# The factor of the normalised h by an addition and a power on POOL, for each sequence, in place of a logarithm and an exponential on ScalarE

## The chip, the cores and the metric

The kernel runs on one core of one Trainium2 chip. The metric is the device time of one execution in microseconds. Its engines are named in the profile as PE (TensorE), ACT (ScalarE), DVE (VectorE), POOL (GpSimd) and SP (SyncE, which issues the DMAs).

## The reference, cut to what matters

Sixteen sequences of 512 tokens with 128 features go through a layernorm, a state space mixer and a feed-forward part, and the result is gated by a quantised branch. The change touches the second root mean square norm, the one of h, whose result hn feeds the feed-forward part:

```python
def _rmsnorm(x, w):
    v = jnp.mean(x * x, axis=-1, keepdims=True)
    return x * jax.lax.rsqrt(v + EPS) * w        # EPS = 1e-06

h = x + _mixer(_rmsnorm(x, norm1_w), ...)
hn = _rmsnorm(h, norm2_w)
ffn = jax.nn.silu(hn @ gate_w.T) * (hn @ up_w.T) @ down_w.T
return h + ffn
```

## The kernel before

The sixteen sequences are taken in eight pairs (BP = 2). A pair has T = 1024 tokens, held as NT = 8 tiles of 128 tokens, CB = 4 to a sequence. Each engine has its own program, written out by hand, that goes through the stages k = -1 to 7: in stage k the pair k (current) is finished while pair k + 1 (next) is prepared and pair k + 2 is normalised. Stages -1 and 0 and the last three are written out, the others run as a loop of two. Engines meet through semaphores alone: a wait stands in front of an instruction, and what is behind it in the same engine's program waits as well. The order inside a stage is the order of the calls in each engine's `stage` function.

Around the change, in a stage with a current and a next pair:

- VectorE adds the mixer's output to xn and gets h, `add_mixer` (L1054), once for each sequence of the pair. Between the two stand the products of the queries (L1162, L1165). Behind them come the two products hn = h x factor, `rms_normalise_h` (L1073), and then `convolve` (L1007), three taps on each of the two halves of u.
- ScalarE copies the decays (`evacuate_decays`, L773 and L777), takes the squares of h with their sums over the features in `hst[:, 0]` (`squares`, L737: four tiles of the first sequence, then, behind the copy of kc (L784), four of the second), and turns the sums into factors in `hst[:, 1]` (`norm_of_h`, L742 and L744): a logarithm of sum/128 + 1e-6, and an exponential with the factor -0.5. It then copies the queries (`evacuate_qc`, L791), applies the last tap of u (`last_tap`, L796), copies the transposed hn (`evacuate_hnT`, L748) and loads the table of silu (L899).
- The functions that ScalarE runs come from table sets, and a load stands in its program wherever the set changes: L813 (logarithm and exponential), L859 (arctangent and sine), L876 (logarithm and exponential once more, for the factors of h) and L899 (silu).
- POOL makes the differences of the decays (L304 to L315) early in the stage and then waits for kc, to compute ke (L325), the queries' own part (L330) and its blocks (L335, L338); later the gate's scale and bias (L343, L345) and the output (L353, L355). The layernorm's factors are already made on POOL, by powers of -0.5 on 128x8 (`norm_factors`, L280 and L289).
- TensorE projects the next pair's u (L365), transposes hn (`normalised_to_features`, L531), projects the second half of u, and goes through the gate and up matmuls (L516).

The last stage has no next pair. There ScalarE makes the factors of each sequence by itself, right behind its squares, with a table load ahead of them (L865), and hn of the first sequence stands ahead of the second `add_mixer` on VectorE.

Of the kernel before, what the change touches and what calls it, by code (L numbers as in the profile page):

```python
# [68 lines left out]
def build(nc, x, w_in, w_rep, w_gu, w_out, w_down, w_q, cols, rows, out):  # L69
# [3 lines left out]
    with ExitStack() as ctx:  # L73
# [6 lines left out]
        def sems(names):  # L80
# [18 lines left out]
        mhalf = sb("mhalf", [P, NT])  # L99
        eps = sb("eps", [P, 2, NT])  # L100
        turn = sb("turn", [P, 1])
# [81 lines left out]
        (keT_mm, keT_ready, g_mm, gs_ready, within_mm, ku_mm, state, o_mm, skip_added, yg_ready, out_mm, h_ready,  # L183
         h_sq, h_ln, h_rstd, hn_ready, hnT_mm, hnT_ready, gu_mm, gsilu, ff_ready, down_mm,
         gq_mm, g_scaled, g_wscaled, g_bias, g_ready, s_ready, sg_done, res_ready) = sems(
            "keT_mm keT_ready g_mm gs_ready within_mm ku_mm state o_mm skip_added yg_ready out_mm h_ready "
            "h_sq h_ln h_rstd hn_ready hnT_mm hnT_ready gu_mm gsilu ff_ready down_mm "
            "gq_mm g_scaled g_wscaled g_bias g_ready s_ready sg_done res_ready")
# [5 lines left out]
        LATER = SEM_DMA * len(later_loads)  # L194
        POOL_SET_FIRST = 6

# [68 lines left out]
        def _(pool):  # L265
# [3 lines left out]
            nc.gpsimd.memset(eps[:, 0, :], 1e-5).then_inc(pool_set, 1)  # L269
            nc.gpsimd.memset(eps[:, 1, :], 1e-6).then_inc(pool_set, 1)  # L270
            nc.gpsimd.memset(tiny[:], 1e-6).then_inc(pool_set, 1)
            nc.gpsimd.memset(quarter[:], TWO_PI / 4).then_inc(pool_set, 1)
# [17 lines left out]

            pool.wait_ge(pool_set, 3)
            norm_factors(0)

            def stage(k, par):
# [3 lines left out]
                if has_next(k):  # L298
# [18 lines left out]
                    if not has_cur(k):  # L317
                        norm_factors(k + 2)

                    blocks = "p c (k t) -> p c k t"  # L320
                    pool.wait_ge(rt_ready, n + 1)
# [391 lines left out]
        def _(act):  # L713
# [24 lines left out]

            def norm_of_h(k, js, n_sq, count):

                act.wait_ge(h_sq, NT * k + n_sq)
                A(hst[:, 1, js], hst[:, 0, js], ACT.Ln, scale=1.0 / P, bias=tiny[:]).then_inc(h_ln, 1)  # L742
                act.wait_ge(h_ln, count)
                A(hst[:, 1, js], hst[:, 1, js], ACT.Exp, scale=-0.5).then_inc(h_rstd, 1)  # L744

            def evacuate_hnT(k, W, b):
# [72 lines left out]
            def stage(k, par):  # L819
# [37 lines left out]
                if has_n:  # L857
# [4 lines left out]
                    if not cur:  # L862
                        last_tap(n, 1, nxt)
                if not has_n:
                    act.preload_act_table_set("natural_log_exp_and_others")  # L865
                if has_n:
                    act.wait_ge(frac, n + 1)
                    reused(act, q_parts, n)
                    A(trig[:, 0], th[:], ACT.Sin, scale=TWO_PI).then_inc(sin_ready, 1)

                    if cur:
                        A(rk[:], th[:], ACT.Abs).then_inc(fabs, 1)
                    act.wait_ge(fabs, n + 1)
                    A(trig[:, 1], rk[:], ACT.Sin, scale=-TWO_PI, bias=quarter[:]).then_inc(cos_ready, 1)
                    if cur:
                        act.preload_act_table_set("natural_log_exp_and_others")  # L876
                    evacuate_decays(n)
                if cur:
                    squares(k, 0)
                if cur and not has_n:  # L880
                    norm_of_h(k, slice(0, CB), CB, k + 1)
                    evacuate_hnT(k, X[:], 0)
                    squares(k, 1)
                    norm_of_h(k, slice(CB, NT), NT, k + 2)
                    evacuate_hnT(k, X[:], 1)
                if has_n:
                    evacuate_kc(n)
                if cur and has_n:
                    squares(k, 1)
                    norm_of_h(k, slice(0, NT), NT, k + 1)  # L890
                if has_n:
# [61 lines left out]
        def _(dve):  # L953
# [108 lines left out]
            def scale_later_weights():  # L1062
                dve.wait_ge(later_in, LATER)
                V.tensor_scalar(wgu[:], wgu[:], c(C_N2), None, ALU.mult).then_inc(scaled_later, 1)
                dve.wait_ge(alog_set, 1)
                V.tensor_tensor(selc[:], row[:, R_SELC:R_SELC + 2, :].rearrange("p r (j m) -> p (r j) m", m=HL),
                                row[:, R_ALOG, 0:HL].unsqueeze(1).broadcast_to([P, 4, HL]),
                                ALU.mult).then_inc(scaled_later, 1)

            def rms_normalise_h(b):  # L1070

# [32 lines left out]
            def stage(k, par):  # L1104
# [103 lines left out]
                if not has_n:  # L1208
                    dve.wait_ge(h_rstd, k + 1)
                    rms_normalise_h(0)  # L1210
                    add_mixer(k, par, 1)
                    dve.wait_ge(h_rstd, k + 2)
                    rms_normalise_h(1)
                if cur and has_n:
                    key_steps()
                    keys(W2)
                    add_mixer(k, par, 0)
                    queries(W2)
                    add_mixer(k, par, 1)
                    dve.wait_ge(h_rstd, k + 1)  # L1220
                    rms_normalise_h(0)
                    rms_normalise_h(1)
                    convolve(n, nxt, 0, W1)
                    convolve(n, nxt, 1, W2)
# [103 lines left out]
```

## Time and profile before

| | |
|---|---|
| median of 3 runs | 531.99 us (530.52 to 533.13) |
| the profiled execution | 530.97 us |
| its span, first to last instruction | 529.1 us |
| busy share of the span: PE, DVE, ACT, POOL | 86%, 75%, 62%, 42% |
| table loads of ScalarE, us each | 1.28 |
| granted TensorE clock, mean | 0.94 |

An engine that is busy for most of the span need not set the end; the chain of waits, followed back from the last instruction, tells which engine's work came last at each point. The seven stages with a current and a next pair take some 60 us each, and the rows below are from the third of them, from 181 to 240 us, unless their label says otherwise.

### The profile page before, as it was taken

Reading aid. Unit: us, or ns where it says so; the run is one execution under the profiler, and the core shown is the slowest. Engines: PE = TensorE matmul, PEld = TensorE weight load, DVE = VectorE, ACT = ScalarE, POOL = GpSimd, SP = SyncE. Lnnn points to the kernel's source line nnn. Section 1 sums busy time; section 2 is a strip of 40 time slices with the busy share of each in tenths; the row PEclk is TensorE's granted clock in tenths of the full one; section 3 lists DMA queues with packets and bytes.
Section 4 is the critical chain, followed back from the end, with each engine's and each line's share of the span. In section 5 each row is a group of like instructions: output and inputs, shape, how many; then the busy total and the mean of one; then the engine's idle time right before and its main releaser. Section 6 shows DMA issues by size and latency. Waiting matters only on the chain.

```text
span 529.1 us, 12577 instructions
## 1 busy us (share of the span) xinstructions
PE 455.0 (86%) x5120; PEld 294.5 (56%) x5120; DVE 395.7 (75%) x659; ACT 329.1 (62%) x591; POOL 221.1 (42%) x202
## 2 busy tenths in 40 slices
PE   0738699999889979996999997999799999999795
PEld 0324385467634766455764586446673487448644
DVE  6799798888778787884588787798887589734622
ACT  2675576775586756774457775677558766861261
POOL 4066332438162561537206373425806351634006
PEclk9957889999899999998599998999989999999899
DMA  6000200012001020012000120010200020001101
GB/s 205 27 0 0 81 4 1 1 41 84 1 1 40 22 62 1 1 41 84 2 1 0 41 71 13 0 31 11 82 1 0 2 64 20 1 1 38 47 0 40
DMA packets 26438, 15.39 MB, mean 29 GB/s; under 512 B 1040, under 2 KB 25872, under 8 KB 26384
## 3 DMA queue, kind: packets, MB, share of 16 engines
q1 hardware_dynamic: 26384, 14.60, 9.4%
q8 instruction: 43, 0.70, 0.6%
q14 instruction: 11, 0.09, 0.1%
HBM read 10.40 MB, written 4.19 MB: 28 GB/s over the span
## 4 chain that ended last, share of the span: by engine, by line
PE 48%; DVE 27%; POOL 8%; issue 8%; ACT 6%; DMA 2%; POOLq 0%; DVEq 0%; ACTq 0%
DVE u L1007 10%; PE W L516 9%; PE W L539 8%; PE W L365 7%; PE W L478 4%; PE W L450 3%; PE Y L499 3%; PE W L395 3%; PE W L432 2%; DVE qq L1165 2%; DVE u L1036 2%; DMA xa<-in_x 2%; DVE u L1046 2%; POOL st L280 2%; DVE xn L971 2%
## 5 line engine op out<-in xcount | busy, mean ns | idle before, releaser
L516 PE MATMUL W<-hnT,wgu 128*128 128x512 f32 (+1 forms) x192 | 89.7, 604 | 8.9 <-DVE u L1007 6.7
L1007 DVE SCALAR_TENSOR_TENSOR u<-W,col,u 128x1018 f32<-128x1018 f32 (+2 forms) x48 | 60.8, 1278 | 9.8 <-ACT u L796 8.6
L516 PEld LDWEIGHTS W<-hnT,wgu 128*128 128x128 f32 (+1 forms) x192 | 32.8, 180 | 58.5 <-issue 31.6
L325 POOL TENSOR_TENSOR ke<-kc,rt 128x1024 f32<-128x1024 f32 x8 | 15.7, 1967 | 117.1 <-ACT kc L784 89.0
L365 PE MATMUL W<-xrT,win 128*128 128x512 f32 x128 | 62.3, 601 | 0.2 <-DVE u L1007 0.2
L343 POOL TENSOR_TENSOR g<-g,row 128x1024 f32<-128x1024 f32 x8 | 18.9, 2360 | 95.1 <-ACT g L756 95.1
L1018 DVE TENSOR_TENSOR gs<-W,row 128x1024 f32<-128x1024 f32 x32 | 39.0, 1220 | 19.3 <-PE W L450 19.2
L539 PEld LDWEIGHTS W<-wd,ff 128*128 128x128 f32 (+1 forms) x384 | 44.0, 191 | 8.7 <-issue 7.0
L539 PE MATMUL W<-wd,ff 128*128 128x128 f32 (+1 forms) x384 | 46.8, 278 | 1.4 <-ACT sz L825 1.3
L478 PE MATMUL W<-gs,uT 128*64 128x128 f32 x512 | 40.6, 308 | 2.7 <-DVE u L1036 2.6
L1113 DVE TENSOR_TENSOR ff<-sg,W 128x1024 f32<-128x1024 f32 (+1 forms) x23 | 28.0, 1217 | 16.9 <-ACT sg L905 13.4
L353 POOL TENSOR_TENSOR g<-g,h 128x512 f32<-128x512 f32 x16 | 20.4, 1278 | 46.1 <-DVE h L1060 46.1
L450 PE MATMUL W<-qcb,kc 32*32 32x64 f32 (+3 forms) x2048 | 37.5, 247 | 1.8 <-issue 1.8
L478 PEld LDWEIGHTS W<-gs,uT 128*64 128x64 f32 x512 | 31.9, 154 | 7.6 <-issue 2.8
L450 PEld LDWEIGHTS W<-qcb,kc 32*32 32x32 f32 x2048 | 30.3, 109 | 9.9 <-issue 8.7
L905 ACT ACTIVATE sg<-W 128x1024 f32<-128x1024 f32 (+1 forms) x24 | 24.6, 1024 | 15.3 <-PE W L516 14.8
L365 PEld LDWEIGHTS W<-xrT,win 128*128 128x128 f32 x128 | 21.5, 192 | 20.5 <-issue 19.4
L737 ACT ACTIVATE hn<-h 128x128 f32<-128x128 f32 x64 | 18.9, 298 | 19.9 <-DVE h L1054 19.9
L1036 DVE SCALAR_TENSOR_TENSOR u<-u,col,W 128x512 f32<-128x512 f32 x32 | 22.4, 743 | 4.6 <-PE W L491 4.6
L1046 DVE TENSOR_TENSOR u<-u,sz 128x512 f32<-128x512 f32 x32 | 25.3, 831 | 0.0
L335 POOL TENSOR_TENSOR qcb<-q,rt 128x768 f32<-128x768 f32 (+2 forms) x24 | 24.8, 1062 | 0.9 <-POOL q L330 0.6
L971 DVE TENSOR_SCALAR xn<-xa,mv,st 128x128 f32<-128x128 f32 x64 | 24.1, 442 | 0.6 <-POOL st L280 0.6
(153 smaller groups left out, 1001.6 us busy)
## 6 DMA issues: line engine op xcount, KB each, us to landing
xa<-in_x SPq DMA_DIRECT2D x8, 512.0 KB, 3.8
xf<-in_x SPq DMA_DIRECT2D x8, 512.0 KB, 4.5
out<-res SPq DMA_DIRECT2D x16, 256.0 KB, 2.4
row<-in_rows SPq DMA_DIRECT2D x1, 576.0 KB, 4.9
row<-in_rows SPq DMA_DIRECT2D x1, 384.0 KB, 4.3
wgu<-in_w_gu SPq DMA_DIRECT2D x1, 352.0 KB, 5.1
win<-in_w_in SPq DMA_DIRECT2D x1, 272.0 KB, 4.3
wd<-in_w_down SPq DMA_DIRECT2D x1, 192.0 KB, 5.7
```

Source lines behind the costliest of these rows:

```text
L335: TT(qc[:, :, i, SUB * (i + 1):].rearrange(blocks, t=SUB), q0b[:, :, i + 1:, :], later.unsqueeze(3).broadcast_to([P, NT, NSUB - 1 - i, SUB ...
L365: return mm(W[:, SEQ * b:SEQ * b + SEQ], w, xrT[:, par, b, TAPS - 1:], start=True, stop=True)
L450: last[e] = mm(W[s0:s0 + SUB, SEQ * e + P * j + s0:SEQ * e + P * j + P], kc[r, CB * b + j, s0:s0 + SUB], qc[r, CB * b + j, i, s0:], start= ...
L478: i_ = mm(W0[DH * e:DH * e + DH, SEQ * c_ + P * j:SEQ * c_ + P * j + P], uT[:, CB * b + j, DH * hh:DH * hh + DH], gs[:, hh, P * j:P * j + ...
L516: return mm(W[0:w, SEQ * b:SEQ * b + SEQ], wgu[:, which, P * f:P * f + w], hnT[:, SEQ * b:SEQ * b + SEQ], start=True, stop=True)
L539: i_ = mm(W0[:, P * j:P * j + P], ff[0:w, f, P * j:P * j + P], wd[0:w, f, :], start=(f == 0), stop=(f == 2))
L971: V.tensor_scalar(xn[:, par, j, :], xa[:, j, :], mv[:, j, 0:1], st[:, 1, j:j + 1], ALU.subtract, ALU.mult).then_inc(xn_ready, 1)
L1007: V.scalar_tensor_tensor(uv, W[:].rearrange("p (b t) -> p b t", b=BP)[:, :, 0:SEQ - sh], c(C_CW + TAPS * c_ + i), uv, ALU.mult, ALU.add).t ...
L1018: V.tensor_tensor(gs[:, 2 * c_:2 * c_ + 2, :].rearrange("p e (c t) -> p (e c) t", t=P), chunks((W1, W2)[c_][:]), mask2, ALU.mult).then_inc ...
L1036: V.scalar_tensor_tensor(u[:, par, c_, tt], u[:, par, c_, tt], c(C_D + c_), W0[:, SEQ * c_:SEQ * c_ + SEQ], ALU.mult, ALU.add).then_inc(sk ...
L1046: V.tensor_tensor(u[:, par, c_, tt], u[:, par, c_, tt], sz[:, c_, tt], ALU.mult).then_inc(yg_ready, 1)
L1113: V.tensor_tensor(ff[0:w, f, :], sg[0:w, :], (W1, W0, W0)[f][0:w, :], ALU.mult).then_inc(ff_ready, 1)
```

## The change

The eighth table load (L865) and the seven of L876 are gone, as are the logarithm and the exponential. POOL adds 128 x 1e-6 to the sums of squares and raises them to -0.5, for each sequence by itself; the missing factor, the root of 128, goes into the gate and up weights when they are scaled in the setup. VectorE waits for each sequence's factors by itself. On POOL the new operations stand behind the differences of the decays and ahead of ke.

```diff
-        eps = sb("eps", [P, 2, NT])
+        eps = sb("eps", [P, 3, NT])
...
+            nc.gpsimd.memset(eps[:, 2, :], P * 1e-6).then_inc(pool_set, 1)
...
+            def factors_of_h(k, b):
+                js = slice(CB * b, CB * b + CB)
+                pool.wait_ge(h_sq, NT * k + CB * b + CB)
+                TT(hst[:, 1, js], hst[:, 0, js], eps[:, 2, js], ALU.add).then_inc(h_eps, 1)
+                pool.wait_ge(h_eps, 2 * k + b + 1)
+                TT(hst[:, 1, js], hst[:, 1, js], mhalf[:, js], ALU.pow).then_inc(h_rstd, 1)
...
                     if not has_cur(k):
                         norm_factors(k + 2)
 
+                if has_cur(k):
+                    for b in range(BP):
+                        factors_of_h(k, b)
+                if has_next(k):
                     blocks = "p c (k t) -> p c k t"
                     pool.wait_ge(rt_ready, n + 1)
                     pool.wait_ge(kc_ready, n + 1)
...
-            def norm_of_h(k, js, n_sq, count):
-
-                act.wait_ge(h_sq, NT * k + n_sq)
-                A(hst[:, 1, js], hst[:, 0, js], ACT.Ln, scale=1.0 / P, bias=tiny[:]).then_inc(h_ln, 1)
-                act.wait_ge(h_ln, count)
-                A(hst[:, 1, js], hst[:, 1, js], ACT.Exp, scale=-0.5).then_inc(h_rstd, 1)
...
-                if not has_n:
-                    act.preload_act_table_set("natural_log_exp_and_others")
...
-                    if cur:
-                        act.preload_act_table_set("natural_log_exp_and_others")
                     evacuate_decays(n)
                 if cur:
                     squares(k, 0)
                 if cur and not has_n:
-                    norm_of_h(k, slice(0, CB), CB, k + 1)
                     evacuate_hnT(k, X[:], 0)
                     squares(k, 1)
-                    norm_of_h(k, slice(CB, NT), NT, k + 2)
                     evacuate_hnT(k, X[:], 1)
...
                 if cur and has_n:
                     squares(k, 1)
-                    norm_of_h(k, slice(0, NT), NT, k + 1)
...
-                V.tensor_scalar(wgu[:], wgu[:], c(C_N2), None, ALU.mult).then_inc(scaled_later, 1)
+                V.tensor_scalar(wgu[:], wgu[:], c(C_N2), float(np.sqrt(P)), ALU.mult, ALU.mult).then_inc(scaled_later, 1)
...
-            def rms_normalise_h(b):
+            def rms_normalise_h(k, b):
+
+                dve.wait_ge(h_rstd, 2 * k + b + 1)
...
-                    dve.wait_ge(h_rstd, k + 1)
-                    rms_normalise_h(0)
-                    rms_normalise_h(1)
+                    rms_normalise_h(k, 0)
+                    rms_normalise_h(k, 1)
```

POOL's order in a stage with both pairs, before; rx are the differences of the decays, q is q0, the queries' own part:

```order
L315 TENSOR_SCALAR rx<-rx 128x4x16
L325 TENSOR_TENSOR ke<-kc,rt 128x1024 [waits keT_mm,kc_ready,rt_ready]
L330 TENSOR_TENSOR q<-qcb,rt 128x1024 [waits o_mm,qd_ready]
L335 TENSOR_TENSOR qcb<-q,rt 128x8x96 [waits g_mm,qa_ready]
L335 TENSOR_TENSOR qcb<-q,rt 128x8x64
```

And with the change:

```order
L325 TENSOR_SCALAR rx<-rx 128x4x16
L297 TENSOR_TENSOR hst<-hst,eps 128x4 [waits h_sq]
L299 TENSOR_TENSOR hst<-hst,mhalf 128x4 [waits h_eps]
L297 TENSOR_TENSOR hst<-hst,eps 128x4 [waits h_sq]
L299 TENSOR_TENSOR hst<-hst,mhalf 128x4 [waits h_eps]
L339 TENSOR_TENSOR ke<-kc,rt 128x1024 [waits keT_mm,kc_ready,rt_ready]
L344 TENSOR_TENSOR q<-qcb,rt 128x1024 [waits o_mm,qd_ready]
```

ke is the same instruction, and now stands behind two waits for the squares of h.

ScalarE's order from the sine to the copy of the queries, before:

```order
L874 ACTIVATE trig<-rk,quarter 128x513 [waits fabs]
L876 ACT_TABLE_LOAD
L773 ACTIVATE rt<-X 128x192 [waits q0_ready,rx_mm]
L777 ACTIVATE rho<-rt 128x128x2 [waits state,rt_ready]
L737 ACTIVATE hn,hst<-h 128x128 [waits h_ready]
L737 ACTIVATE hn,hst<-h 128x128 x3
L784 ACTIVATE kc<-W 128x1024 [waits ke_ready,g_mm,kc_mm]
L737 ACTIVATE hn,hst<-h 128x128 [waits h_ready]
L737 ACTIVATE hn,hst<-h 128x128 x3
L742 ACTIVATE hst<-hst,tiny 128x8 [waits h_sq]
L744 ACTIVATE hst<-hst 128x8 [waits h_ln]
L791 ACTIVATE qcb<-W 128x32x32 [waits qa_ready,g_mm,qc_mm]
```

And with the change:

```order
L879 ACTIVATE trig<-rk,quarter 128x513 [waits fabs]
L780 ACTIVATE rt<-X 128x192 [waits q0_ready,rx_mm]
L784 ACTIVATE rho<-rt 128x128x2 [waits state,rt_ready]
L751 ACTIVATE hn,hst<-h 128x128 [waits h_ready]
L751 ACTIVATE hn,hst<-h 128x128 x3
L791 ACTIVATE kc<-W 128x1024 [waits ke_ready,g_mm,kc_mm]
L751 ACTIVATE hn,hst<-h 128x128 [waits h_ready]
L751 ACTIVATE hn,hst<-h 128x128 x3
L798 ACTIVATE qcb<-W 128x32x32 [waits qa_ready,g_mm,qc_mm]
```

The table load and the two functions on hst are out of the row, and nothing else has moved.

ScalarE's last stage with the change:

```order
L751 ACTIVATE hn,hst<-h 128x128 [waits h_ready]
L751 ACTIVATE hn,hst<-h 128x128 x3
L755 ACTIVATE hnT<-X 128x512 [waits hnT_mm]
L751 ACTIVATE hn,hst<-h 128x128 [waits h_ready]
L751 ACTIVATE hn,hst<-h 128x128 x3
L755 ACTIVATE hnT<-X 128x512 [waits hnT_mm]
L899 ACT_TABLE_LOAD
```

Its load of the silu set is still there, as before; the load ahead of the first squares is not.

## Rows read from the trace of the kernel before

**Rows 1.** The page's chain of waits, by line, whole span.
```profile
PE 48%; DVE 27%; POOL 8%; issue 8%; ACT 6%; DMA 2%; POOLq 0%; DVEq 0%; ACTq 0%
```
**Rows 2.** The chain in order of time, 207 to 222: start us, us, what.
```profile
207.31 1.23 DVE qq L1165
...
213.83 1.29 DVE u L1007
...
221.61 0.70 PE W L516
```
**Rows 3.** Timeline of ScalarE: start us, us, engine, line, operation, count, [idle before it <-releaser].
```profile
201.98 1.28 ACT L876 ACT_TABLE_LOAD   x1
...
206.72 0.31 ACT L737 ACTIVATE hn<-h 128x128 f32<-128x128 f32 x1 [2.65 <-DVE h L1054]
...
210.30 0.19 ACT L737 ACTIVATION_READ_ACCUMULATOR hn<-h 128x1 f32 x1
...
210.86 0.21 ACT L744 ACTIVATE hst<-hst 128x8 f32<-128x8 f32 x1
210.97 1.01 ACT L791 ACTIVATE qcb<-W 128x1024 f32<-128x1024 f32 x1
```
**Rows 4.** Timeline of VectorE.
```profile
211.10 1.57 DVE L1073 TENSOR_TENSOR hn<-h,hst 128x512 f32<-128x512 f32 x2 [1.96 <-ACT hst L744]
```
**Rows 5.** Timeline of TensorE.
```profile
212.33 1.05 PE L531 MATMUL W<-row,hn 128*128 128x128 f32 x8
...
217.79 4.51 PE L516 MATMUL W<-hnT,wgu 128*128 128x512 f32 x9 [0.98 <-DVE u L1007]
```
**Rows 6.** Timeline of POOL.
```profile
189.11 1.64 POOL L289 TENSOR_TENSOR st<-st,mhalf 128x8 f32<-128x8 f32 x1
190.72 1.07 POOL L304 TENSOR_TENSOR ekq<-big 128x512 f32<-128x512 f32 x1
...
209.55 1.97 POOL L325 TENSOR_TENSOR ke<-kc,rt 128x1024 f32<-128x1024 f32 x1 [14.71 <-ACT kc L784]
212.06 2.39 POOL L330 TENSOR_TENSOR q<-qcb,rt 128x1024 f32<-128x1024 f32 x1 [0.54 <-ACT qcb L791]
...
228.82 2.36 POOL L343 TENSOR_TENSOR g<-g,row 128x1024 f32<-128x1024 f32 x1 [9.55 <-ACT g L756]
```
**Rows 7.** Lines L278 and L280, all eight: duration ns min/median/max, first and last start.
```profile
L278 POOL TENSOR_TENSOR st<-mv,eps x8: 200/204/208, 7.0 to 373.2; 128x8 f32<-128x8 f32 x8
L280 POOL TENSOR_TENSOR st<-st,mhalf x8: 1637/1714/1796, 7.3 to 373.5; 128x8 f32<-128x8 f32 x8
```
**Rows 8.** Timeline of POOL, last stage.
```profile
523.81 1.26 POOL L353 TENSOR_TENSOR g<-g,h 128x512 f32<-128x512 f32 x1
...
525.15 1.26 POOL L355 TENSOR_TENSOR res<-g,xf 128x512 f32<-128x512 f32 x1
```
**Rows 9.** VectorE and POOL side by side: line L330, and four rows of timelines.
```profile
L330 POOL TENSOR_TENSOR q<-qcb,rt x8: 1906/2300/2392, 46.0 to 455.2; 128x1024 f32<-128x1024 f32 x8
211.10 0.97 DVE L1073 TENSOR_TENSOR hn<-h,hst 128x512 f32<-128x512 f32 x1 [1.96 <-ACT hst L744]
72.16 0.36 POOL L310 TENSOR_TENSOR rx<-big 128x64 f32<-128x64 f32 x1
72.17 0.90 DVE L1128 SCALAR_TENSOR_TENSOR sr<-dt,omega,sr 128x512 f32<-128x512 f32 x1
128.12 0.74 DVE L1128 SCALAR_TENSOR_TENSOR sr<-dt,omega,sr 128x512 f32<-128x512 f32 x1
```
**Rows 10.** Timeline of the last stage, all engines.
```profile
505.77 0.19 ACT L737 ACTIVATION_READ_ACCUMULATOR hn<-h 128x1 f32 x1
...
506.56 0.69 DVE L1073 TENSOR_TENSOR hn<-h,hst 128x512 f32<-128x512 f32 x1 [2.10 <-ACT hst L744]
...
507.53 0.60 PE L531 MATMUL X<-row,hn 128*128 128x128 f32 x4
```

More of the change, by code:

```diff
@@ L183, in build @@
         (keT_mm, keT_ready, g_mm, gs_ready, within_mm, ku_mm, state, o_mm, skip_added, yg_ready, out_mm, h_ready,
-         h_sq, h_ln, h_rstd, hn_ready, hnT_mm, hnT_ready, gu_mm, gsilu, ff_ready, down_mm,
+         h_sq, h_eps, h_rstd, hn_ready, hnT_mm, hnT_ready, gu_mm, gsilu, ff_ready, down_mm,
          gq_mm, g_scaled, g_wscaled, g_bias, g_ready, s_ready, sg_done, res_ready) = sems(
             "keT_mm keT_ready g_mm gs_ready within_mm ku_mm state o_mm skip_added yg_ready out_mm h_ready "
-            "h_sq h_ln h_rstd hn_ready hnT_mm hnT_ready gu_mm gsilu ff_ready down_mm "
+            "h_sq h_eps h_rstd hn_ready hnT_mm hnT_ready gu_mm gsilu ff_ready down_mm "
             "gq_mm g_scaled g_wscaled g_bias g_ready s_ready sg_done res_ready")
@@ L194, in build @@
         LATER = SEM_DMA * len(later_loads)
-        POOL_SET_FIRST = 6
+        POOL_SET_FIRST = 7
         def c(k, n=1):
@@ L289, in norm_factors @@
                 TT(st[:, 4, :], st[:, 3, :], mhalf[:], ALU.pow).then_inc(r1, 1)
-            pool.wait_ge(pool_set, 3)
+            def factors_of_h(k, b):
[4 more added lines that the diff above has]
+                TT(hst[:, 1, js], hst[:, 1, js], mhalf[:, js], ALU.pow).then_inc(h_rstd, 1)
+            pool.wait_ge(pool_set, 4)
             norm_factors(0)
@@ L1208, in stage @@
                 if not has_n:
-                    dve.wait_ge(h_rstd, k + 1)
-                    rms_normalise_h(0)
+                    rms_normalise_h(k, 0)
                     add_mixer(k, par, 1)
-                    dve.wait_ge(h_rstd, k + 2)
-                    rms_normalise_h(1)
+                    rms_normalise_h(k, 1)
                 if cur and has_n:
@@ L1219, in stage @@
                     add_mixer(k, par, 1)
-                    dve.wait_ge(h_rstd, k + 1)
-                    rms_normalise_h(0)
-                    rms_normalise_h(1)
+                    rms_normalise_h(k, 0)
+                    rms_normalise_h(k, 1)
                     convolve(n, nxt, 0, W1)
```

## The prediction

> **What bounds the kernel now.** I read the chain of waits first. Of the steady stages it is made of TensorE and VectorE work; ScalarE has 6% of it and the two functions that the change removes have no line in it [rows 1]. In the third stage, which I take as the pattern (seven stages join a current and a next pair and repeat it), the chain around the normalisation of h runs: VectorE's products of the queries, TensorE's matmuls, ScalarE's first tap of u, then six taps on VectorE from 213.83 on, and behind the last of them TensorE's gate matmuls at 221.61 [rows 2]. hn is on none of these pieces.
>
> Then ScalarE's timeline [rows 3]. The table load that goes ends at 203.26; ScalarE copies the decays and then sits idle 2.65 us until h comes from VectorE. The last square ends at 210.49 (210.30 + 0.19), the exponential at 211.07. VectorE has waited for it 1.96 us, runs the two products for hn, and is done at 212.67 (211.10 + 1.57) [rows 4], but its taps start only at 213.83, since they wait for the tap of ScalarE. So hn has 1.16 us of slack on VectorE. TensorE puts hn's transposes behind the projection of u at 212.33 and sits idle 0.98 us ahead of 217.79 [rows 5], so its own slack is of the same kind. POOL sits idle 14.71 us ahead of ke at 209.55 and 9.55 us ahead of g at 228.82 [rows 6].
>
> **What goes.** Seven table loads of 1.28 us, and an eighth in the last stage. Each of the seven ends ahead of idle time that h from VectorE ends (2.65 us here), so it gives back 0; the eighth, ahead of the last stage's squares, is followed by an idle ScalarE too. The logarithm and the exponential end 0.58 us after the last square, inside the slack of hn: 0 on the path in the seven stages. The cover is the wait of VectorE for u's tap; should it go, 0.6 us a stage could be won.
>
> **What comes on POOL.** For each sequence one addition and one power on 128x4. An addition of 128x8 takes 0.20 us [rows 7]; I take 0.20. The power on 128x8 takes 1.64 us where nothing disturbs it. On 128x4 no row shows it. Its bounds are the addition's 0.20 (a power that costs nothing more) and 1.64 (the cost is by the instruction). I take 0.92, that is 0.20 fixed and half of the 1.44 above it, since POOL's other operations grow with the elements. A dependent instruction on POOL starts 0.08 us after the one before it ends (523.81 + 1.26, 525.15) [rows 8], and one that waits for ScalarE as long after that (ScalarE's copy ahead of the query step ends at 211.98, POOL starts at 212.06) [rows 3, 6].
>
> For the second sequence: squares end 210.49, addition 210.57 to 210.77, power 210.85 to 211.77. The first sequence is done by 209.6, also with the query product (to 208.54) in the addition's way, and its hn by 210.3. The extra memset and the second factor in the scaling of the weights lie in the setup, beside loads: 0.
>
> **What is queued behind the wait.** POOL is in order, and both pairs now stand ahead of ke, which before started at 209.55. It now starts as the second power ends, and then runs 1.97 us over the place where hn of the second sequence wants to run. Both read two tensors of SBUF. [rows 9] show what that costs: hn began at 211.10 while ke ran to 211.52, and took 0.97 us where its partner needed some 0.6 to 0.7; it ended 0.55 us after ke did, as if it had done nothing before. In reverse, the query step on POOL took 2.39 us where it started 0.07 us after hn, against 1.91 us free. So the two do not share; one waits for the whole of the other. By the Trainium skill, page SBUF — State Buffer, section "SBUF: two separate sides", a VectorE operation with two SBUF inputs and a GpSimd operation take a shared pair of ports as an exclusive lock, and the one that starts first keeps it for the whole instruction; by that rule, the trace agrees, here in both directions.
>
> Who is first? After a power POOL's next, independent instruction starts 0.03 us ahead of the power's end (189.11 + 1.64 against 190.72) [rows 6]; ke's waits have all been met by then. VectorE starts 0.03 us after the end of what it waited for (211.07, 211.10) [rows 3, 4]. That puts ke 0.07 us ahead. At 72.16 POOL was ahead by 0.01 and VectorE's operation took 0.90 us instead of 0.74 [rows 9]: POOL won. So I take it that ke is first.
>
> Then ke runs 211.74 to 213.70 and hn ends at 214.25. VectorE's next instruction overlaps the end of one by 0.09 (0.97 + 0.69 against 1.57 for the pair) [rows 4, 9, 10], so the taps start at 214.16 instead of 213.83: **0.33 us a stage, 2.3 us in seven**. TensorE does the second transposes at 214.3 instead of 212.8 and is 1.5 us late for what follows; its 0.98 idle and its wait for the last tap ahead of 221.61 [rows 2, 5] take up about as much, so it adds nothing of its own. ke, the query step and the four behind it end some 3 us later, and the 9.55 us idle ahead of g cover that: 0.
>
> **The last stage.** Here h of the second sequence is on the path, and ke does not run. The last square ends 505.96, hn starts 506.56 and ends 507.25; TensorE is free for its transposes at 507.53, 0.28 later [rows 10]. Now: addition from 506.04, power 506.32 to 507.24, hn 507.28 to 507.97, transposes at 508.01: 0.48 us later. The table load behind the last copy of hnT stays in ScalarE's order and moves along, so nothing is given back: **+0.5 us**. With a power of 1.64 it is +1.2, with one of 0.20 it is 0.
>
> **Sum.** 2.3 + 0.5 = 2.8 us on the profiled 530.97, that is 533.8; the profiled execution is 1.0 under the median of the runs, so as a median **534.8 us**. With a power of 0.75 to 1.2 us this case gives 533.4 to 537.0.
>
> **Rivals.**
> A. VectorE gets in first, or the power is so short that ke is through in time. Then hn of the second sequence ends by 212.5, the seven stages cost 0 and only the last stage's 0.5 is left: 532.5, no change. For it: the lead of POOL is only 0.07 us, and starts in a trace need not be the moment at which a port is taken. Against it: the case at 72.16. It decides where ke starts later than hn. This is the other side of my forecast.
> B. The power costs by the instruction, 1.64. The first hn then runs 210.36 to 211.04 in the way of the second addition, the second power ends at 212.82, ke at 214.75 and hn at 215.30: taps at 215.21, 1.38 us late, 9.7 in seven, 1.2 in the last stage: 542.9. For it: the only power in the trace has one size. Against: eight elements fit a cost of 0.18 each.
> C. The table load was on ScalarE's path after all, as the decays that it delays feed POOL and TensorE. 7 x 1.28 = 9.0 us: 523.0. Against: idle time behind each of them, and the decays are not waited for until ke, which waits for kc. By the Trainium skill, page ScalarE: Activation LUTs, section "What ACT_TABLE_LOAD costs", each switch also has a drain of 1.38 us, which would make this 18.6 us and 513.4; the trace disagrees, as ScalarE goes on 0.02 us after a load.
>
> **How the numbers follow.** What a measurement can tell from no change here is 0.5%, 2.7 us. Forecast 0.50, A 0.30, B 0.14, C 0.06. The forecast's own spread lies on both sides of +2.7: 0.29 slower, 0.21 same. With B slower is 0.44 (0.29 + 0.14, and 0.01 of A with a longer last stage), same 0.50, faster 0.06. The forecast stays with the likeliest case, 534.8. The range takes A with a microsecond and a half of scatter below it, 531.0, and the upper bound of the forecast case with half of the way to B, 540.0; B and C are left out, 0.20.
>
> **What would show it.** Right: ke starts within 0.1 us of the second power's end in seven stages, hn of the second sequence takes 2.4 us instead of 0.68, the first tap of u starts 0.3 late behind hn instead of behind ScalarE, the power on 128x4 near 0.92. Wrong: hn at 0.68 with ke stretched to 2.5 (A); a power of 1.6 (B); the stages shorter by the table load (C). In the last stage, the second transposes 0.5 us later against the squares.

## The result and the profile after

The changed kernel takes **535.05 us** in the median of 42 runs (529.08 to 541.73), and the kernel before 530.9 us beside it (42 runs, 524.68 to 539.29). The ratio is **1.0064, interval 1.0043 to 1.0084**: some 3.4 us slower, between 2.3 and 4.5. The ratio goes by the fast runs alone, those within 1.5% of the fastest of the same kernel, while the two medians, of all runs, lie 4.15 us apart. The profiled execution took 536.97 us, its span is 535.2 us and its granted clock 0.934 in the mean (0.940 in the profiled execution before).

The page's chain of waits of the changed kernel, by engine:

```profile
PE 44%; issue 19%; DVE 16%; POOL 12%; ACT 7%; DMA 1%; POOLq 1%; DVEq 0%; ACTq 0%
```

POOL has 12% of the chain where it had 8% [rows 1], VectorE 16% where it had 27%. ScalarE works 314.2 us in all instead of 329.1 and the kernel is slower all the same: ScalarE's busy time was not what bound it. Over half of "issue" in this chain is in four pieces, one of 13.20 us in the third stage and three of 13.0 to 18.6 us in others, and each ends where POOL begins its first addition of a stage. POOL waits through them for squares of h, so the time in them belongs to what leads up to the squares.

The lines of the factors and of hn, by source line: executions, duration ns min/median/max, first and last start.

```profile
L297 POOL TENSOR_TENSOR hst<-hst,eps x16: 201/202/522, 89.9 to 511.4; 128x4 f32<-128x4 f32 x16
L299 POOL TENSOR_TENSOR hst<-hst,mhalf x16: 1006/1024/1367, 90.5 to 511.7; 128x4 f32<-128x4 f32 x16
L1075 DVE TENSOR_TENSOR hn<-h,hst x16: 691/694/2453, 91.6 to 512.8; 128x512 f32<-128x512 f32 x16
```

The power on 128x4, the price that no row of before showed, is 1.02 us in the median where I took 0.92. And hn, 0.69 us in its shortest, has a longest of 2.453.

Where that is, the timelines of the third stage show. VectorE of the changed kernel (start us, us, engine, line, operation, [idle before it <-releaser]):

```profile
212.77 0.69 DVE L1075 TENSOR_TENSOR hn<-h,hst 128x512 f32<-128x512 f32 x1 [0.61 <-POOL hst L299]
214.91 2.45 DVE L1075 TENSOR_TENSOR hn<-h,hst 128x512 f32<-128x512 f32 x1 [1.46 <-POOL hst L299]
217.29 1.27 DVE L1007 SCALAR_TENSOR_TENSOR u<-W,col,u 128x1018 f32<-128x1018 f32 x1
```

And POOL beside it:

```profile
211.10 0.52 POOL L297 TENSOR_TENSOR hst<-hst,eps 128x4 f32<-128x4 f32 x1 [13.24 <-ACT hn L751]
211.70 1.04 POOL L299 TENSOR_TENSOR hst<-hst,mhalf 128x4 f32<-128x4 f32 x1
213.59 0.20 POOL L297 TENSOR_TENSOR hst<-hst,eps 128x4 f32<-128x4 f32 x1 [0.85 <-ACT hn L751]
213.87 1.01 POOL L299 TENSOR_TENSOR hst<-hst,mhalf 128x4 f32<-128x4 f32 x1
214.85 1.97 POOL L339 TENSOR_TENSOR ke<-kc,rt 128x1024 f32<-128x1024 f32 x1
```

Read the times around 214.9 together. The second power ends at 214.88 (213.87 + 1.01). ke starts at 214.85, 0.03 ahead of that end; hn of the second sequence starts at 214.91, 0.03 behind it, and so 0.06 behind ke. ke then takes its free 1.97 us, and hn takes 2.45 instead of 0.69: it ends at 217.36, 0.54 after ke's 216.82, as before in [rows 9]. The first tap of VectorE starts at 217.29, as hn leaves the engine; no wait stands beside it any more. The same order of starts, with the 0.03 on either side, is there in all seven stages.

TensorE in the same stretch:

```profile
215.35 0.60 PE L545 MATMUL W<-row,hn 128*128 128x128 f32 x4
217.42 0.66 PE L545 MATMUL W<-row,hn 128*128 128x128 f32 x4 [1.47 <-DVE hn L1075]
217.92 1.88 PE L379 MATMUL W<-xrT,win 128*128 128x512 f32 x4
219.63 3.60 PE L530 MATMUL W<-hnT,wgu 128*128 128x512 f32 x8
223.43 3.70 PE L530 MATMUL W<-hnT,wgu 128*128 128x512 f32 x8 [0.20 <-ACT sg L905]
```

Before, the eight transposes of both sequences ran in one piece, and TensorE waited 0.98 us for a tap later on [rows 5]. Now it waits 1.47 us between the two sequences, and the later wait for the tap is gone. What is left of it is 0.20 us for sg, the silu of the gate, which ScalarE computes behind its table load. The wait of 1.47 us did not cost TensorE its clock: the granted clock is 1.00 from 210 to 240. The chain of waits names that new path (start us, us, what):

```profile
214.91 2.46 DVE hn L1075
...
217.42 0.66 PE W L545 x4
218.08 1.73 PE W L379 x4
...
221.06 0.54 ACT L899
...
222.35 1.03 ACT sg L905
```

Before, six taps of VectorE led to the gate matmuls [rows 2]. Now the way leads from hn through TensorE's transposes and its projection of u to ScalarE's tap, the table load at L899, sg and the gate matmuls.

The last stage of the changed kernel, timeline of its engines:

```profile
511.17 0.19 ACT L751 ACTIVATION_READ_ACCUMULATOR hn<-h 128x1 f32 x1
...
511.43 0.20 POOL L297 TENSOR_TENSOR hst<-hst,eps 128x4 f32<-128x4 f32 x1 [4.14 <-ACT hn L751]
511.71 1.01 POOL L299 TENSOR_TENSOR hst<-hst,mhalf 128x4 f32<-128x4 f32 x1
512.75 0.69 DVE L1075 TENSOR_TENSOR hn<-h,hst 128x512 f32<-128x512 f32 x1 [2.90 <-POOL hst L299]
513.50 0.66 PE L545 MATMUL X<-row,hn 128*128 128x128 f32 x4 [0.41 <-DVE hn L1075]
```

The last square ends at 511.36 and the second transposes start 2.14 us later; before it was 1.57 (505.96 to 507.53, [rows 10]).

**Where the time went.** The whole of a stage is read best from intervals, as differences of start times. In the table "hn 2 ends" is the end of the second sequence's hn, "tap" is VectorE's first tap and "scores" VectorE's first mask of scores of the following pair, each after the start of the query product qq (gs is the mask of scores); "last" is from the end of the last square to the end of the last output. Each is worked out from the timelines of the profiled execution, in us; a range is over the six stages before the seventh, whose stretch to the scores is 1.2 us shorter in both kernels.

```
kernel    hn 2 ends       tap             scores          scores, 7th   last
before     5.13 to 5.36    6.46 to 6.52   32.43 to 32.52  31.21         20.45
after      6.99 to 7.03    6.91 to 6.96   32.93 to 33.02  31.67         21.08
```

For the third stage the scores are read from these rows, the first of the kernel before (its qq started at 207.31 [rows 2]), the other two of the changed one:

```profile
239.74 1.23 DVE L1018 TENSOR_TENSOR gs<-W,row 128x1024 f32<-128x1024 f32 x1 [0.23 <-PE W L450]
...
210.34 1.23 DVE L1167 TENSOR_TENSOR qq<-trig,qm 128x1024 f32<-128x1024 f32 x1
...
243.27 1.23 DVE L1018 TENSOR_TENSOR gs<-W,row 128x1024 f32<-128x1024 f32 x1 [0.23 <-PE W L464]
```

The tap is 0.39 to 0.49 us later, 0.44 in the mean, the scores 0.46 to 0.57, in sum 3.6 us over seven stages. The last stage adds 0.63. Together that is 4.2 us, inside the interval of the runs and near its upper end. The profiled executions differ by 6.0 us. TensorE was granted half its clock for some 70 us of the one and some 63 us of the other (from the means of 0.934 and 0.940), and that is where the rest most likely lies: such stretches fall out differently from one execution to the next, as the first experiment shows. Whether the change adds to them by itself, two executions can't tell.

### The profile page after: what moved, and what is told of

It is laid out like the page before. It is cut to its first block, busy times and chain, and to the rows that moved or that the text cites. A ratio compares the mean times of both kernels' runs of the same rounds, so it can differ in the third digit from the quotient of the medians.

```text
span 535.2 us, 12592 instructions
## 1 busy us (share of the span) xinstructions
PE 455.9 (85%) x5120; PEld 295.0 (55%) x5120; DVE 405.2 (76%) x659; ACT 314.2 (59%) x565; POOL 242.5 (45%) x235
## 4 chain that ended last, share of the span: by engine, by line
PE 44%; issue 19%; DVE 16%; POOL 12%; ACT 7%; DMA 1%; POOLq 1%; DVEq 0%; ACTq 0%
PE W L530 11%; PE W L553 8%; PE W L379 7%; DVE hn L1075 3%; PE W L464 3%; PE W L492 2%; POOL hst L299 2%; PE W L446 2%; ACT sg L905 2%; POOL st L281 2%; POOL ekq L315 2%; PE W L425 2%; POOL g L367 1%; DMA xa<-in_x 1%; PE Y L513 1%
## 5 line engine op out<-in xcount | busy, mean ns | idle before, releaser
L530 PE MATMUL W<-hnT,wgu 128*128 128x512 f32 (+1 forms) x192 | 87.9, 600 | 2.8 <-ACT sg L905 1.4
L297 POOL TENSOR_TENSOR hst<-hst,eps 128x4 f32<-128x4 f32 x16 | 5.4, 340 | 126.6 <-ACT hn L751 126.6
L492 PE MATMUL W<-gs,uT 128*64 128x128 f32 x512 | 43.8, 325 | 2.2 <-DVE u L1036 2.1
L464 PE MATMUL W<-qcb,kc 32*32 32x96 f32 (+3 forms) x2048 | 38.4, 249 | 1.6 <-issue 1.5
L492 PEld LDWEIGHTS W<-gs,uT 128*64 128x64 f32 x512 | 34.5, 164 | 7.6 <-issue 3.9
L1075 DVE TENSOR_TENSOR hn<-h,hst 128x512 f32<-128x512 f32 x16 | 23.4, 1460 | 17.5 <-POOL hst L299 17.5
L803 ACT ACTIVATE u<-W,col 128x1024 f32<-128x1024 f32 x16 | 19.2, 1202 | 14.3 <-PE W L379 14.3
```

What stands on the lines that cost most here:

```text
L464: last[e] = mm(W[s0:s0 + SUB, SEQ * e + P * j + s0:SEQ * e + P * j + P], kc[r, CB * b + j, s0:s0 + SUB], qc[r, CB * b + j, i, s0:], start= ...
L492: i_ = mm(W0[DH * e:DH * e + DH, SEQ * c_ + P * j:SEQ * c_ + P * j + P], uT[:, CB * b + j, DH * hh:DH * hh + DH], gs[:, hh, P * j:P * j + ...
L530: return mm(W[0:w, SEQ * b:SEQ * b + SEQ], wgu[:, which, P * f:P * f + w], hnT[:, SEQ * b:SEQ * b + SEQ], start=True, stop=True)
L1075: V.tensor_tensor(hn[:, cc], h[:, cc], hst[:, 1, cc].unsqueeze(2).broadcast_to([P, CB, P]), ALU.mult).then_inc(hn_ready, 1)
```

## Experiments

My theory after the trace: the order of starts at the end of the second power decides everything, ke ahead of hn costs the seven stages, and the power's length costs the last one. The rival was that hn is late simply because the factors come later. A second rival: the removed table load brings something back that hides in the sum. Each ratio below is to runs of the kernel before that were made beside the experiment: 533.34 us in the median of 29 for experiments 1, 3 and 4, 532.15 us in the median of 23 for experiments 5 to 8. A measured time is therefore not to be set against the 530.9 us above.

**1. ke held back until hn of the second sequence is done.** The factors stay on POOL.

```diff
                         factors_of_h(k, b)
+                if has_cur(k) and has_next(k):
+                    pool.wait_ge(hn_ready, 2 * k + 2)
                 if has_next(k):
```

> ke waits until both products for hn are done. Theory (ke takes the shared ports first and holds the second product up): the second product takes 0.69 instead of 2.45, ends 1.8 earlier, the first tap of u starts 6.5 after the start of the query product as before the change (it is 6.95 with the change), ke starts some 1 later and nobody waits for it. The seven stages then cost 0, the last stage keeps its 0.6: +0.6 us against the kernel before, 3.7 under the changed one. Rival (the powers themselves are late): the product is short but the taps stay at 6.9, and the time at +3.4. Rival (ke is what the next stage waits for): slower than the changed kernel.

Measured: 531.09 us in the median of 12, ratio to before 0.9968, interval 0.9932 to 1.0005. VectorE in the third stage:

```profile
211.33 0.69 DVE L1077 TENSOR_TENSOR hn<-h,hst 128x512 f32<-128x512 f32 x1 [1.46 <-POOL hst L299]
...
213.27 1.28 DVE L1009 SCALAR_TENSOR_TENSOR u<-W,col,u 128x1018 f32<-128x1018 f32 x1 [1.25 <-ACT u L805]
```

POOL:

```profile
212.19 1.97 POOL L341 TENSOR_TENSOR ke<-kc,rt 128x1024 f32<-128x1024 f32 x1 [0.89 <-DVE hn L1077]
```

hn is back at 0.69 us, VectorE waits 1.25 us for ScalarE's tap again, and ke, the query step and all behind them start later still without anyone noticing. Tap and scores stand where they stood before in all seven stages (6.46 to 6.52 and 32.43 to 32.52), the last stage keeps its 21.09. So the late factors alone cost nothing in the seven stages; what costs is ke ahead of hn. By the stages this kernel should stand 0.6 us above the one before. The interval ends just under that ratio, so the timing does not add to what the intervals say: it excludes the +3.4 us of the change.

Its profiled execution was 3.2 us faster than the profiled one before (527.73 against 530.97), and nothing in the edit explains that. The third stage accounts for more than all of it. Both kernels are shown by the same windows (columns: stretch, us, busy us of PE, PEld, DVE, ACT, POOL, granted clock, DMA share, GB/s), first the kernel before:

```profile
247.00:250.00 3.00, 1.99 (x69) 1.54 (x71) 0.62 (x1) 0.00 (x0) 2.69 (x5) 0.57 0.81 233
250.00:264.00 14.00, 14.00 (x237) 11.08 (x239) 8.47 (x14) 6.30 (x10) 3.77 (x7) 0.50 0.03 8
```

and the kernel of this experiment:

```profile
247.00:250.00 3.00, 3.00 (x79) 2.55 (x81) 1.75 (x3) 0.00 (x0) 2.38 (x5) 0.50 0.75 207
250.00:264.00 14.00, 13.41 (x297) 11.03 (x295) 12.50 (x21) 7.73 (x13) 3.62 (x6) 0.99 0.01 4
```

TensorE falls from 2.4 to 1.2 GHz at about the same place, near 247, but here it is back after 3.4 us and there after 17.1. From the scores to the next query product this stage takes 29.74 us instead of 34.90. Two kernels that agree to 0.1 us up to the scores in all seven stages can thus stand 5.2 us apart in what follows in one of them, so stages are compared from here on by intervals at full clock and totals by many runs.

**2. A short instruction between the second power and ke.** Nothing is waited for; ke only starts some tenths later. The product writes a part of a tile that no one reads.

```diff
                         factors_of_h(k, b)
+                if has_cur(k) and has_next(k):
+                    TT(st[:, 6, :], mhalf[:], mhalf[:], ALU.mult)
                 if has_next(k):
```

> One small product of 128x8 stands on POOL between the second power and ke, so that ke starts some 0.13 later, after VectorE has started. Theory (who starts first keeps the ports): the second product for hn waits only for the small one, 0.8 to 0.9 instead of 2.45, and ke is stretched from 1.97 to about 2.4; taps as before the change at 6.5. Rival (ports go to POOL whatever starts first, or the wait is not for ports): the product stays at 2.4 or more, up to 2.6.

Measured: 534.06 us in a single execution, too few for a ratio; the trace is what counts here. VectorE:

```profile
214.84 0.69 DVE L1077 TENSOR_TENSOR hn<-h,hst 128x512 f32<-128x512 f32 x1 [1.45 <-POOL hst L299]
```

POOL:

```profile
214.77 0.20 POOL L334 TENSOR_TENSOR st<-mhalf 128x8 f32<-128x8 f32 x1
214.93 2.43 POOL L341 TENSOR_TENSOR ke<-kc,rt 128x1024 f32<-128x1024 f32 x1
```

ke now starts 0.09 us behind hn instead of 0.06 ahead of it, and the roles are turned: hn takes 0.69 and ke 2.43. Tap and scores are as before in all seven stages. I had expected hn at 0.8 to 0.9, waiting for the short product. It did not wait at all, although that product starts 0.07 us ahead of it. Why such a product costs hn nothing, while ke with the same lead costs it 1.76, this run doesn't settle: it is short, and it reads one tensor twice.

**3. The kernel before with a second table load.** If a load in that place is worth something to remove, it must cost something to add.

```diff
                     if cur:
+                        act.preload_act_table_set("silu_and_others")
                         act.preload_act_table_set("natural_log_exp_and_others")
```

> The kernel before with a second table load (silu, then logarithm) at L876 in the seven stages. Theory (the load removed by the change lay in idle time): the decays are copied 1.28 later, the squares start when h comes, no other interval moves by over 0.1: 0 us. Rival (the load was on a path and its removal gave something back that hides a larger loss): up to 7 x 1.28 = +9.0 us.

Measured: 533.55 us, ratio 0.9987, interval 0.9942 to 1.0033. ScalarE's timeline:

```profile
203.81 1.28 ACT L876 ACT_TABLE_LOAD   x1
205.10 1.28 ACT L877 ACT_TABLE_LOAD   x1
206.39 0.33 ACT L773 ACTIVATE rt<-X 128x192 f32<-128x192 f32 x1
...
208.53 0.31 ACT L737 ACTIVATE hn<-h 128x128 f32<-128x128 f32 x1 [1.35 <-DVE h L1055]
```

The added load is taken from the idle time ahead of the squares, 1.35 us of it left where 2.65 were [rows 3], and all intervals are those of before (at most 0.01 us apart), the last stage's too. In the changed kernel the same idle time grew instead, to 4.08 us:

```profile
209.74 0.31 ACT L751 ACTIVATE hn<-h 128x128 f32<-128x128 f32 x1 [4.08 <-DVE h L1054]
```

So the load that the change removes in the seven stages was worth nothing, and rival C falls. The eighth was not tested by itself; the idle time ahead of the last stage's first squares grew in the same way, from 3.99 us before to 5.28 us with the change.

**4. The changed kernel with its silu load moved forward.** The new chain passes the load at L899; this puts it behind the cosine, where the removed one had been.

```diff
                     A(trig[:, 1], rk[:], ACT.Sin, scale=-TWO_PI, bias=quarter[:]).then_inc(cos_ready, 1)
+                    if cur:
+                        act.preload_act_table_set("silu_and_others")
...
-                act.preload_act_table_set("silu_and_others")
+                if not cur:
+                    act.preload_act_table_set("silu_and_others")
```

> The changed kernel with the silu set loaded right behind the sine, in the idle time, instead of ahead of the first gate; the last stage has no load then. Theory (VectorE's taps, 0.45 late, and TensorE's row behind the late hn each make about 0.5 of delay): sg starts 1.3 earlier, the taps stay at 6.95, and a stage gains what TensorE was later than the taps, 0.1: 0.5 to 1 us under the changed kernel. Rival (the gate's wait for the table is what the stage pays): 7 x 0.5 = 3.5 us under it.

Measured: 535.08 us, ratio to before 1.0073, interval 1.0028 to 1.0118. sg starts 11.17 to 11.29 us after the query product instead of 11.97 to 12.02, and what it waits for is TensorE:

```profile
221.08 1.02 ACT L908 ACTIVATE sg<-W 128x1024 f32<-128x1024 f32 x1 [0.51 <-PE W L530]
```

The tap stays at 6.91 to 6.96 and the scores come at 32.85 to 32.93 in six stages: 0.08 to 0.09 us earlier than in the changed kernel, 0.4 later than before. In the seventh they come at 31.68, no earlier than with the change. The last stage, which has no load at all here, takes 20.99 us instead of 21.08. By the intervals that is some 0.6 us in all, the lower end of what was expected, and too little for the times to show. The load on the new path accounts for less than a tenth of a microsecond per stage; hn behind ke is the rest.

**5. One addition and one power on 128x8 for the pair, ke behind them.** The change takes the factors in two halves; this undoes it. It is also a test of what happens when both products for hn meet an operation of POOL.

```diff
-                if has_cur(k):
+                if has_cur(k) and has_next(k):
+                    factors_of_pair(k)
+                elif has_cur(k):
                     for b in range(BP):
```

with

```python
            def factors_of_pair(k):
                pool.wait_ge(h_sq, NT * k + NT)
                TT(hst[:, 1, :], hst[:, 0, :], eps[:, 2, :], ALU.add).then_inc(h_eps, 2)
                pool.wait_ge(h_eps, 2 * k + 2)
                TT(hst[:, 1, :], hst[:, 1, :], mhalf[:], ALU.pow).then_inc(h_rstd, 2)
```

> The changed kernel with one addition and one power for the pair (128x8) in the seven stages, ke behind them as there; the last stage by sequence as there. Theory (whoever starts first keeps the ports, and what waits comes next): the power takes 1.64, ke starts 0.07 ahead of the first product and holds it to 0.55 after its own end; then the query step, which has been waiting, goes ahead of the second product. The taps start 9.9 after the start of the query product instead of 6.5: 3.4 a stage, with the last stage's 0.6 some +25 us. Rival (only the lateness of the power counts, 0.6 more than with the change): +8 us at the most.

Measured: 572.36 us, ratio 1.0732, interval 1.0662 to 1.0801. POOL:

```profile
224.34 1.67 POOL L305 TENSOR_TENSOR hst<-hst,mhalf 128x8 f32<-128x8 f32 x1
225.97 1.96 POOL L347 TENSOR_TENSOR ke<-kc,rt 128x1024 f32<-128x1024 f32 x1
227.89 2.36 POOL L352 TENSOR_TENSOR q<-qcb,rt 128x1024 f32<-128x1024 f32 x1
```

TensorE:

```profile
228.63 1.04 PE L553 MATMUL W<-row,hn 128*128 128x128 f32 x4 [2.77 <-DVE hn L1083]
230.86 1.11 PE L553 MATMUL W<-row,hn 128*128 128x128 f32 x4 [1.19 <-DVE hn L1083]
231.77 3.62 PE L387 MATMUL W<-xrT,win 128*128 128x512 f32 x4
```

and a window of that stretch, columns as above:

```profile
230.00:240.00 10.00, 9.07 (x19) 4.24 (x20) 7.82 (x7) 5.45 (x7) 5.08 (x5) 0.72 0.00 1
```

The first hn is held up behind ke, the query step follows on POOL's heels and the second hn is held up behind that: 2.4 us each, where the pair took 1.57 before. The tap comes at 10.01 to 10.06 us after the query product (9.9 expected), 3.5 later than before. But the scores are 5.1 to 6.2 late and not 3.5. TensorE waited 2.77 us for the first hn, and as this wait ended its granted clock fell: it is 1.00 from 225.9 to 228.6 and 0.50 from 228.8 to 235.4. In that stretch lie a second wait of 1.19 us and the projection of u, which took 3.62 us where it takes 1.88 at full clock. The expectation had priced the ports and not the clock: the ratio makes it 39.0 us, where some 25 were expected.

**6. The same with ke behind hn.** As 5, with the wait of experiment 1.

```diff
+                if has_cur(k) and has_next(k):
+                    pool.wait_ge(hn_ready, 2 * k + 2)
                 if has_next(k):
```

> The same with ke waiting for both products. Theory: the power of 1.64 ends 5.2 after the start of the query product, the products end at 6.5 or just under it, where the taps start anyway (6.5), so a stage loses at most 0.1; with the last stage's 0.6: +0.6 to +1.3 us. Rival (a late factor costs by itself, ports or not): +4 us or more.

Measured: 533.15 us, ratio 1.004, interval 0.9982 to 1.0097. VectorE:

```profile
211.83 1.29 DVE L1085 TENSOR_TENSOR hn<-h,hst 128x512 f32<-128x512 f32 x2 [3.54 <-POOL hst L305]
213.04 1.27 DVE L1017 SCALAR_TENSOR_TENSOR u<-W,col,u 128x1018 f32<-128x1018 f32 x1
```

A power of 1.67 us, which ends 5.33 us after the start of the query product where the second short one ended at 4.54, uses up the slack of VectorE: the second hn ends at 6.62 to 6.66, the tap comes at 6.54 to 6.58 without a wait ahead of it, and a stage grows by 0.10 to 0.20 us (scores 32.56 to 32.65, 31.31 in the seventh). The expectation, at most 0.1 a stage, was a little too low: the stages sum to 1.0 us and with the last one to 1.65. This is what a pure delay of the factors costs. A power as long as rival B's would thus cost under 2 us with ke out of the way, and not the 10.9 of rival B.

**7. Experiment 1 with ScalarE's factors in the last stage.** Logarithm, exponential and their table load only where POOL's path is the longer one.

```diff
-                if has_cur(k):
+                if has_cur(k) and has_next(k):
                     for b in range(BP):
                         factors_of_h(k, b)
+                if has_cur(k) and has_next(k):
+                    pool.wait_ge(hn_ready, 2 * k + 2)
...
+                if not has_n:
+                    act.preload_act_table_set("natural_log_exp_and_others")
...
                 if cur and not has_n:
+                    last_factors(k, 0)
                     evacuate_hnT(k, X[:], 0)
                     squares(k, 1)
+                    last_factors(k, 1)
                     evacuate_hnT(k, X[:], 1)
```

The new `last_factors`, not shown, runs the logarithm and the exponential on one sequence's sums.

> ke behind the products, and in the last stage the factors on ScalarE by a logarithm and an exponential as before the change, with the table load of their own. Theory (the change costs 0.52 a stage by the ports and 0.63 in the last stage by the longer way over POOL, and gives nothing back): the last square to the last output takes 20.45 as before the change instead of 21.09, all stages as before: 0 us. Rival (the load removed in seven stages is worth something): under the kernel before by over 1 us.

Measured: 530.25 us, ratio 0.998, interval 0.9946 to 1.0014. Tap and scores as before, and the last stage again 20.45 us. With both causes undone, ke ahead of hn and the longer way of the last stage, the kernel is the one before in every interval of the table, so the two are the whole of the change's cost there. Together with experiment 1, from which its ratio can't be told, it is also the best that came out of the study, and it beats the kernel before by nothing that can be measured. There was no time in the seven table loads that it saves.

**8. ke at its old place, the factors behind it.** POOL does ke first as before, then the factors, then the query step.

```diff
-                if has_cur(k):
+                if has_cur(k) and not has_next(k):
                     for b in range(BP):
                         factors_of_h(k, b)
...
                     TT(ke[:].rearrange(blocks, t=SUB), kc[:].rearrange(blocks, t=SUB), to_end, ALU.mult).then_inc(ke_ready, 1)
+                    if has_cur(k):
+                        for b in range(BP):
+                            factors_of_h(k, b)
```

> The changed kernel with ke in its old place, ahead of all factors of h (both sequences behind it, ahead of the query step). Theory: ke no longer stands in the way, but the factors wait for it and the query step (1.9) then starts 0.07 ahead of the second product: the product ends 9.2 after the start of the query product, the taps start at 9.1 instead of 6.5: 2.6 a stage, some +19 us. Rival (it is the delay of ke that costs): as the kernel before, within 1 us.

Measured: 562.1 us, ratio 1.0543, interval 1.0466 to 1.0621. VectorE:

```profile
229.67 0.69 DVE L1078 TENSOR_TENSOR hn<-h,hst 128x512 f32<-128x512 f32 x1 [3.69 <-POOL hst L299]
231.26 2.39 DVE L1078 TENSOR_TENSOR hn<-h,hst 128x512 f32<-128x512 f32 x1 [0.90 <-POOL hst L299]
```

POOL:

```profile
229.89 1.34 POOL L299 TENSOR_TENSOR hst<-hst,mhalf 128x4 f32<-128x4 f32 x1
231.20 1.91 POOL L347 TENSOR_TENSOR q<-qcb,rt 128x1024 f32<-128x1024 f32 x1
```

Now the query step is the independent instruction behind the second power. It starts 0.06 us ahead of hn, and the same thing happens with another instruction: hn 2.39 instead of 0.69. The tap comes at 9.20 to 9.43 us (9.1 expected). As in experiment 5 the scores are later than the tap alone makes them, by 4.1 to 5.2 us in six stages, and the 28.9 us that the ratio makes are more than the expected 19. The second power took 1.34 us instead of 1.01 here: it had started 0.22 behind the first hn, which ran for another 0.47.

## Why the prediction was right where it was, and where it missed

The forecast case is the one that happened, with its sign and its place. That the measured median, 535.05, lies 0.25 us from the forecast 534.8 is in part luck: the forecast started from 531.99, the median of three runs, and added 2.8; over 42 runs the kernel before has 530.9, and the change costs 3.4 to 4.2. The terms had these sizes.

- **The price of the power on 128x4**, taken half way between 0.20 and 1.64 as 0.92, measured 1.01 to 1.04. With 1.64 to 1.67 for eight elements the two sizes fit a cost by the element, some 0.16 us each, above a fixed part of some 0.38. The step that mis-sized it was the fixed part, taken as the addition's 0.20. Rival B, a cost by the instruction, falls with it.
- **Who is first at the ports**: ke 0.06 us ahead of hn in all seven stages, 0.07 forecast. The two rules that gave it, 0.03 us ahead of a power's end on POOL and 0.03 behind it on VectorE, both hold. That the order of starts is the cause and not a companion, experiments 1, 2 and 8 show: ke kept away, ke 0.09 behind, another instruction ahead. Rival A would have needed ke later than hn; it is what experiments 1 and 2 build, and its price for the seven stages, 0, is what their intervals show. That 0.07 us would decide was the least certain step, and the prediction said so with its 0.30 for A. By the Trainium skill, page SBUF — State Buffer, section "SBUF: two separate sides", the one that starts first keeps the shared ports for its whole instruction; the trace agrees, hn 2.45 us behind ke and ke 2.43 behind hn. The short product of experiment 2, which started 0.07 us ahead of hn and cost it nothing, does not fit this, and why stays open.
- **The tap**, forecast 0.33 us late, came 0.44 late. The longer power makes up the 0.1 that is missing. The squares and the addition behaved as worked out. ke, the query step and the four operations behind it end 1.7 us later and not some 3, which changes nothing ahead of an idle time of 9.55.
- **"So it adds nothing of its own"**, said of TensorE, is the step that failed. I had set its later transposes against its idle time and called them about equal. They are not: the chain moved over to TensorE and ScalarE, sg comes at 11.97 to 12.02 us instead of 10.33, and the scores are 0.46 to 0.57 late, about 0.07 more than the tap. Experiment 4 takes the table load out of that path and wins 0.08 back in six of the seven stages, which shows where it was. Over the seven stages this step is worth some 0.5 us.
- **The last stage**, forecast +0.48, cost +0.63. The power is 0.09 of the difference: with it the second transposes come 0.57 later against the squares. The other 0.06 is in these four transposes, which take 0.66 us where they took 0.60 [rows 10]; why was not followed up. Experiment 7 gives all 0.63 back.
- **The table load**: forecast at 0, found at 0 by experiment 3 and by the idle time that grew from 2.65 to 4.08 us. By the Trainium skill, page ScalarE: Activation LUTs, section "What ACT_TABLE_LOAD costs", every switch to another set also has a drain of 1.38 us. The trace does not agree: in experiment 3 the first load starts 0.02 us behind the cosine's end, and the two loads and the copy behind them start 1.28 to 1.29 us apart.

Summed, 7 x 0.51 and 0.63 give 4.2 us by the trace where 2.8 were forecast; the runs give 3.4, from 2.3 to 4.5. Between these the runs can't choose.

## What to carry to other kernels

When work moves between engines of which one can hold the other up, as POOL and VectorE do here, look at what stands behind it in the queue. In the seven stages the moved instructions alone cost nothing (experiment 1). With their end both their follower and the consumer on the other engine could start, and the follower was 0.06 us quicker. If the consumer is the critical one, hold the follower behind it with a wait; where the follower has slack, as ke had here, that costs nothing. And a table load that ends ahead of idle time, as these seven did, is worth nothing to remove: the idle time behind it says so before any run.

## What the runs showed of the hardware

- POOL's power on float32: 1.01 us for 128x4 and 1.67 for 128x8, against 0.20 for an addition of either size.
- Under 0.1 us between two starts decides whether VectorE's hn takes 1.76 us more (ke 0.06 ahead) or POOL's ke 0.46 more (hn 0.09 ahead, experiment 2); with the query step 0.06 ahead it is 1.70 for hn (experiment 8). A product of POOL of 0.20 us with a lead of 0.07 costs hn nothing (experiment 2).
- The length of a stretch at half clock differs between executions at the same place in the program, 3.4 us in one and 17.1 in another, in kernels whose seven stages agree up to the scores (before and experiment 1). What decides it stays open here.
- An added wait of TensorE can cost twice: in experiment 5 an idle time of 2.77 us was followed by 6.6 us at a granted clock of 0.50, where the same work had 1.00 before, and a stage that lost 3.5 us at the tap lost 5.1 to 6.2 in all.
